# Attention kernel: score chunks ten heads ahead in place of eleven, with the rows of maxima and the norms moved in the order

### What is the reference?

```
pre = silu(h @ Wpre + bpre)
logits = einsum('bnc,bmc->bnm', pre, pre) / sqrt(128)
q, k, v = (h @ Wq), (h @ Wk), (h @ Wv)            # 16 heads of 8
score = einsum('bhnd,bhmd->bhnm', q, k) / sqrt(8)
attn = softmax(pi[0] * logits[:, None] + score)   # over m
out = einsum('bhnm,bhmd->bhnd', attn, v)
```

### What was edited?

LEAD, the number of heads by which the score chunks run ahead of the recomputation, goes from 11 to 10. The front stage so has 40 chunks in place of 44, and the last block still has chunks beside its heads 0 to 5 in place of 0 to 4. The maxima of heads 8 to 15 are complete one head later, after head 5, and those of heads 0 to 7 of the following block after head 13. Their rows are turned later too: after step 13 (head 6, second step) in place of step 11, and after step 29 (head 14, second step) in place of step 28. The step at which they are awaited stays. The second turn of the block before's results (`pe_norm(1)`) and its norm come one head earlier, and the two query projections and value projections of block 0 at steps 8 to 11 in place of 12 to 15.

```diff
--- before.py
+++ after.py
@@ -34,7 +34,7 @@
 ROWS = 6 * DH
 CROW = ROWS
 PREV = 64
-LEAD = 11
+LEAD = 10
 FRONT_CHUNKS = 4 * LEAD
 HALF_SELECTS = 2 * (HEADS - 2)
 TURN_AT, PRE_AT, EXP_AT, ROWS_AT = (16, 18), (22, 25), 27, 34
@@ -502,7 +502,7 @@
                 mm = pe.transpose(psum[:, MISC, g * P:(g + 1) * P], av_sb[:, g, k * P:(k + 1) * P], ident[:, :])
             mm.then_inc(nT_done, 1)
 
-        FIRST_TASKS = (0, 1, 2, 3, 4, 5, 6, 7, 12, 13, 14, 15)
+        FIRST_TASKS = tuple(range(12))
 
         def project_half(pe, b, half, bank, w, done):
             pe.matmul(psum[:, bank, :], w, hT[b][:, half * CH:(half + 1) * CH], start=True,
@@ -534,11 +534,11 @@
                 else:
                     pe.wait_ge(l_evac, 8)
                 project_half(pe, 1, half, MISC, w_dh[:, 1, :], k_mm)
-            elif step < 14:
+            elif step < 10:
                 if half:
                     pe.wait_ge(q_out1, 1)
                 else:
-                    pe.wait_ge(cT_evac, 2)
+                    pe.wait_ge(k_out1, 2)
                 project_half(pe, 1, half, MISC, w_dh[:, 0, :], q_mm)
             else:
                 if half:
@@ -623,24 +623,21 @@
                         pe_norm(pe, 0)
                     if first and step in FIRST_TASKS:
                         pe_first_task(pe, step)
-                    if h == 5 and st == 1:
+                    if h == 5 and st == 1 and not first:
+                        pe.wait_ge(norm_done, t * 2 - 1)
+                        pe_norm(pe, 1)
+                    if h == 6 and st == 1:
                         if first:
-                            pe.wait_ge(k_out1, 2)
+                            pe.wait_ge(v_out[1], 2)
                         else:
-                            pe.wait_ge(norm_done, t * 2 - 1)
+                            pe.wait_ge(norm_done, t * 2)
                         pe_max_rows(pe, blk, 1)
-                    if h == 6 and st == 1 and not first:
-                        pe.wait_ge(cT_evac, t * 2 + 2)
-                        pe_norm(pe, 1)
                     if h in (10, 11) and not last:
                         if h == 10 and st == 0:
-                            if first:
-                                pe.wait_ge(v_out[1], 2)
-                            else:
-                                pe.wait_ge(norm_done, t * 2)
+                            pe.wait_ge(cT_evac, t * 2 + 2)
                         if t + 2 < BLOCKS:
                             pe_logits(pe, following(following(blk)), 2 * (h - 10) + st)
-                    if h == 14 and st == 0 and not last:
+                    if h == 14 and st == 1 and not last:
                         pe.wait_ge(l_evac, min(t + 3, BLOCKS) * 4)
                         pe_max_rows(pe, following(blk), 0)
 
@@ -694,8 +691,8 @@
                         dve_max_chunk(dve, ahead, ah, c)
                     if ah % 8 == 7:
                         dve_max_parts(dve, ahead, ah // 8)
-                if h in (4, 6) and not first:
-                    dve_norm(dve, before(blk), (h - 4) // 2)
+                if h in (4, 5) and not first:
+                    dve_norm(dve, before(blk), h - 4)
 
         def sp_block(sp, blk, last=False):
             t, b, i = blk
```

### What did one profiled run look like?

One profiled execution on the slowest core, in us unless ns is written; L12 is line 12 of the kernel. 1 busy time (PEld: TensorE's weight loads), 2 busy tenths in 40 slices (PEclk: granted clock), 3 DMA queues, 4 the chain that ended last, 5 costly groups with the idle time before them and its releaser, 6 DMA issues.

```text
span 638.0 us, 13144 instructions
## 1 busy us (share of the span) xinstructions
PE 572.4 (90%) x5199; PEld 306.5 (48%) x5199; DVE 448.0 (70%) x1338; ACT 360.2 (56%) x442; POOL 106.2 (17%) x119
## 2 busy tenths in 40 slices
PE   5799989999999997999999999999998659888970
PEld 4343645555454453545545545555544355337830
DVE  6688686898788786878978978999803686322323
ACT  3566767667766764676776676666694213123420
POOL 6610088701000040000000000000000000710045
PEclk9999999999999999999999999999998957899995
DMA  4411013004242444101101020010057000113323
GB/s 103 103 53 41 7 64 124 26 14 64 26 78 42 55 84 135 37 2 40 37 2 41 2 38 28 12 40 19 10 188 207 1 0 2 49 50 94 104 63 103
DMA packets 45124, 34.90 MB, mean 55 GB/s; under 512 B 4712, under 2 KB 41832, under 8 KB 44968
## 3 DMA queue, kind: packets, MB, share of 16 engines
q1 hardware_dynamic: 37368, 22.10, 13.4%
q0 software_dynamic: 2768, 9.61, 6.7%
q10 hardware_dynamic: 4928, 2.36, 1.3%
HBM read 22.92 MB, written 10.49 MB: 52 GB/s over the span
## 4 chain that ended last, share of the span: by engine, by line
PE 68%; DVE 11%; DMA 8%; issue 4%; ACT 3%; SPq 2%; POOL 2%; POOLq 0%; ACTq 0%; DVEq 0%
PE psum L599 13%; PE psum L494 13%; PE psum L403 9%; PE psum L413 8%; DMA qz<-q_parts 5%; PE psum L370 5%; DVE junk L423 3%; PE psum L922 2%; PE psum L1418 2%; POOL kd L836 2%; ACT work L664 2%; PE psum L857 2%; PE psum L849 2%; PE psum L380 2%; PE psum L508 2%
## 5 line engine op out<-in xcount | busy, mean ns | idle before, releaser
L423 DVE CUSTOM_DVE_ANT_0 junk<-psum,logits 128x512 bf16<-128x512 f32 x512 | 341.0, 691 | 73.7 <-PE psum L403 38.5
L664 ACT ACTIVATE work<-psum 128x1024 f32<-128x1024 f32 x256 | 251.5, 1021 | 103.6 <-PE psum L599 102.9
L599 PE MATMUL psum<-qd,kd 128*128 128x256 bf16 x1024 | 156.0, 273 | 0.6 <-DMA qd<-cT 0.2
L494 PE MATMUL psum<-work,v_aug 128*9 128x256 f32 x2048 | 152.9, 381 | 0.0
L599 PEld LDWEIGHTS psum<-qd,kd 128*128 128x128 bf16 x1024 | 98.6, 98 | 51.0 <-issue 14.0
L403 PE MATMUL psum<-kd,qz 128*128 128x512 bf16 x286 | 109.0, 383 | 11.0 <-DMA qz<-q_parts 5.9
L413 PE MATMUL psum<-kd,qz 128*32 128x512 bf16 x904 | 89.5, 386 | 5.3 <-DVE row_max L423 5.3
L494 PEld LDWEIGHTS psum<-work,v_aug 128*9 128x9 f32 x2048 | 51.6, 91 | 43.8 <-issue 5.0
L403 PEld LDWEIGHTS psum<-kd,qz 128*128 128x128 bf16 x286 | 27.8, 97 | 63.6 <-DVE row_max L423 40.6
L413 PEld LDWEIGHTS psum<-kd,qz 128*32 128x32 bf16 x904 | 23.6, 95 | 46.6 <-DVE row_max L423 19.2
L816 POOL MEMSET work<- 128x128 f32 x1 | 0.2, 209 | 255.3 <-PE psum L494 255.3
(11 more groups left out here) (202 smaller groups left out, 517.3 us busy)
## 6 DMA issues: line engine op xcount, KB each, us to landing
qd<-q_parts SPq DMA_DIRECT2D x24, 96.0 KB
sorted_tokens<-zero_rows POOLq DMA_DIRECT2D x8, 256.0 KB, 10.0
kd<-L_ffn_gate_up_proj SPq DMA_DIRECT2D x1, 2048.0 KB, 11.5
kd<-sorted_tokens SPq DMA_DIRECT2D x8, 256.0 KB, 2.7
expert_outputs<-kd ACTq DMA_DIRECT2D x8, 256.0 KB, 2.3
qd<-q_parts SPq DMA_DIRECT2D x24, 64.0 KB
k_parts<-kd POOLq DMA_DIRECT2D x6, 256.0 KB, 2.8
kd<-k_parts POOLq DMA_DIRECT2D x6, 256.0 KB, 8.2
```

The costliest lines, as they stand in the source:

```text
L423: dve.tensor_tensor_reduce(out=junk[:, c % 2, :], in0=psum[:, S1B + c % 2, :], in1=logits[:, t % 2, nt, half * CH:(half + 1) * CH], scale= ...
L494: mm = pe.matmul(avp[32 * j:32 * j + DH + 1, g % 2, :], v_aug[:, vb, m, g * GH + j, :], probs[:, g % 2, j, m, :], start=(m == 0), stop=(m ...
L599: mm = pe.matmul(s2p[:, m, :], kd[:, b, h, keys], qd[:, h, :], start=False, stop=True, skip_group_check=True)
L664: act.activation(probs[:, g % 2, h % GH, 4 * st:4 * st + 4, :], s2p[:, 4 * st:4 * st + 4, :], ACT.Exp).then_inc(exp_done, 1)
```

### How fast was the old version?

| what | before |
| --- | --- |
| median of 3 runs | 640.34 us (638.73 to 649.8) |
| profiled execution, its time and its span | 639.77 us, 638.0 us |
| granted TensorE clock, mean of the span | 0.961 |
| TensorE matmul busy | 572.4 us, 90% |
| VectorE busy | 448.0 us, 70% |
| ScalarE busy | 360.2 us, 56% |
| chain of work that ended last | TensorE 68%, VectorE 11%, DMA 8% |
| first matmuls of block 4 and of block 5 (L380) in the chain of waits | 291.17 us, 343.89 us |
| one head of a middle block in the chain of waits | 2.82 us |
| one plain score chunk (L403) of the front stage, in the chain of waits | mostly 0.22 us |
| one score chunk on VectorE (L423, mean) | 691 ns |

### What happened to the run time?

Run time went up by 3.4%.

The kernel after takes 662.25 us (median of 6 runs, 661.04 to 667.29), the kernel before 642.1 us beside it. The ratio is 1.0337, with a 95% interval of 1.0288 to 1.0385: 3.4% slower. The profiled execution has a span of 661.4 us against 638.0 us, 23.4 us more.

The account below looks back on a forecast made before the run. TensorE, with no idle time in a middle block, was taken to bound the kernel, so waits add. 10 + 8.4 + 2 + 0.8 - 1.5, about 20 us on 640, gave 660 us, range 650 to 668.

Parts of the forecast that it names:

- That nothing absorbs a wait in the blocks: Middle block: one head's pieces fill TensorE's 2.82 us, so whatever TensorE must wait for is added to the time.
- The wait at step 0: End of a block: rows had no slack, the copy begins 1.5 us later; TensorE waits about 1.4 us at 7 ends, 10 us.
- The wait at step 16: Middle of a block: rows come at 318.1, head 8 began at 316.91; 1.2 us in 7 blocks, 8.4 us; last block 2 us more.
- The DMA's time: Rows of maxima: a DMA lands 1.84 us after its issue, as in the last block; 4.3 us from copy to landing.
- The front stage: Front stage: loses four chunks, at 0.22 us of TensorE and 0.69 us of VectorE each, saving 1 to 2.8 us.
- the last block, 0.8 us longer: Last block: gets back the four chunks that the front stage loses, for about 0.8 us.
- That VectorE's reductions and the norms only change heads and cost what they did: In the blocks: the norms and VectorE's reductions move to other heads at unchanged cost, so they add nothing to the sum.

### Why was the prediction right?

The forecast was 660 us, from 650 to 668; measured are 662.25 us against 642.1 us. The main cause of the loss is the one it named. The rows of negated maxima, which four small DMAs carry to the recomputation, were turned one step (step 29 in place of 28) and two steps (step 13 in place of 11) later, while the steps that need them, 0 and 16, stayed. With the change TensorE idles 23.5 us for them in 15 waits; before, 0.25 us, in the last block. With both turns put one step earlier and the lead of ten heads kept, the kernel took 640.88 us, a ratio to before of 0.9997 (0.9962 to 1.0033). With the late turns and the old lead of eleven it took 676.28 us. So the place of the turn costs the time, and the shorter lead by itself does not: what it costs in block 0 and what it gives back in blocks 2 and 3 about cancel.

Point by point:

- **That nothing absorbs a wait in the blocks.** The prediction took one head's 2.82 us as filled with TensorE's work. It holds: blocks 1, 2 and 5 wait 2.5 us for the rows and take 55.4 us, where an undisturbed one took 52.7 us before.
- **The wait at step 0, 1.4 us at each of 7 block ends.** Measured are 1.15 to 1.17 us at six and 3.20 us at one, 10.1 us in all against 10 forecast. At the seventh, the end of block 3, the fourth DMA's landing took 2 us longer than elsewhere: issued at 296.61 us, it let TensorE go on at 300.45. Why is not shown; two other kernels with these late rows waited 3.1 and 3.2 us at the same place. So the sum was met partly by luck: six waits were 0.2 us shorter than forecast, and the seventh made up for them. Turning these rows one step earlier gave 9.4 us back (652.83 us in place of 662.25).
- **The wait at step 16, 1.2 us in each of 7 blocks and 2 us more in the last.** Measured are 1.36 us in five of them, 1.85 and 2.04 us in two, and 2.68 us in the last: 13.4 us against 10.4 forecast, the term that was most undersized. In a middle block TensorE was ready 3.1 us after the copy began, as forecast, but from copy to matmul it took 4.47 us in place of 4.3. Turning these rows a step earlier as well gave another 12 us (640.88 in place of 652.83).
- **The DMA's time.** The forecast took 1.84 us from the last issue to the landing from the one place before where it was exposed. The chain of waits after has 1.75 us at step 0 and 1.83 to 1.84 us at step 16, at most of these places; the longest were 3.79 us at the end of block 3 and 3.23 us in the middle of block 0. The Trainium skill, DMA: Bandwidth & Descriptors, under "Latency and other measured facts", speaks of a fixed cost of about 2 us for a DMA, most of it the round trip of the receipt to the target memory; the trace agrees as to the size, with 1.75 to 1.84 us for transfers of 4 KB, and no run here shows which part the receipt has in it.
- **The front stage, 1 to 2.8 us shorter, and the last block, 0.8 us longer.** In the profiled executions the front stage ended 1.7 us sooner. With the same 40 chunks it ended at 62.6 to 63.0 us in three traces and at 64.6 us in a fourth, which alone has a stretch of 3.4 us at the lower clock there. Block 7 took 1.8 us more: its wait for the rows grew by 2.4 us, and the stretch at the lower clock that it had before, 1.6 us by the matmuls in it, is gone. That leaves about 1.0 us for its four more chunks.
- **That VectorE's reductions and the norms only change heads and cost what they did.** This step missed. In block 0 the reduction for heads 8 to 15 moved by a head to where GpSimd negates the keys; its subtraction took 6.28 us, and TensorE idled 5.31 us, against 1.81 and 2.35 us at the same place before. The prediction looked at a middle block only, where GpSimd is idle. Made in three pieces the negation held the subtraction up for 1.06 us only, but the next reduction then met a fill of 6.50 us, and the time was 660.99 us, no gain that can be told.
- **What the change gives back in blocks 2 and 3.** This was not in the sum at all. Before, the first chunk of the following block waited 1.40 us and 4.53 us for its queries, which were loaded while the keys of the second sequence were; with a lead shorter by one head the queries are wanted a head later, and neither wait is left. One head is 2.82 us, so this alone does not cover the 4.53 us: three other kernels with the lead of ten heads still waited 0.80, 1.39 and 1.72 us there. Block 3 took 57.48 us in place of 58.72 though it also waits 4.6 us for the rows, and 53.62 us with both turns a step earlier.
- **TensorE's clock.** Not in the sum either. Within the blocks the granted clock fell to the lower level (1.2 GHz) in two stretches before, 3.4 us in block 3 behind the wait of 4.53 us and 3.4 us in block 7, and in three after, 4.8, 3.4 and 3.4 us of TensorE's work behind waits of 5.31, 3.20 and 2.04 us. At half the speed, half the length of such a stretch is lost; the one in block 7 cost 1.6 us by the same matmuls at either level (6.80 us before, 5.17 us after).

The parts come near the profile's difference of 23.4 us: +23.3 for the rows (23.5 less 0.25), +3.0 for VectorE's stall (5.31 less 2.35), -5.9 for the queries, -1.7 for the front, about +1.0 for the chunks of the last block, and about +2.5 for the clock (an estimate: half of 11.6 us after, less half of 3.4 us and 1.6 us before). That is 22.2 us; the other 1.2 us are spread over the blocks and not assigned. The terms that the forecast had came to 22.6 us against about 20. The three that it left out, +3.0, -5.9 and +2.5 us, cancelled almost wholly. That was luck: without the 5.9 us that came back for the queries the kernel would by this estimate have taken about 668 us, the upper end of the range.

### What carries over to other kernels?

When a lead or a stage is moved, follow every product of it to its next reader and count the steps between, in us, against the time of its whole chain: turn, copy, issues and landing, here 4.3 to 4.5 us from the copy on, where TensorE was ready 3.1 us after the copy began. A wait with no slack is not seen in a profile, since it causes no idle time yet; it is seen when the landing (343.6 us here, worked out from the last issue at 341.77 us and 1.84 us to land) is laid beside the reader's start (343.73 us). Do this in the first and the odd blocks as well as in a middle one: GpSimd's work in block 0 and the late queries in blocks 2 and 3 made these behave otherwise.

### What did the runs show of the hardware?

- A small VectorE instruction can wait for a GpSimd one that runs beside it, though no semaphore joins them. The subtraction of 128x16 elements took 0.23 us alone, 6.28 us beside a GpSimd instruction of 7.98 us, and 1.06 us where that one was cut in three; the copy of 128x16 from f32 to bf16 took 0.20 us alone and 3.74 us beside a fill of 6.50 us, and ended as the fill did. The maxima of the chunks, which read one operand from PSUM, took 0.69 us beside either. The Trainium skill, SBUF — State Buffer, under "SBUF: two separate sides", has GpSimd share one pair of ports with some VectorE forms, among them one with two inputs from SBUF when the GpSimd one reads SBUF; whichever starts first holds the pair for its whole instruction. By that rule the subtraction, with two operands from SBUF and 0.05 us behind the negation, would wait until that ends, and the trace agrees but for 1.65 us: it ended at 94.56 us, the negation by the record at 96.21 us.
- TensorE's granted clock fell behind some of the waits and not behind others. In the kernel after it fell behind one of 2.04 us in block 6, one of 3.20 us in block 4 and during one of 5.31 us in block 0 (at 93.16 us, 2.01 us before TensorE went on), and not behind those of 1.15 to 1.85 us or the one of 2.68 us in block 7. Elsewhere the same sizes went the other way: with the negation in three pieces it fell behind a wait of 1.86 us in block 6 and not behind one of 3.08 us at the end of block 3, and with only the rows of heads 0 to 7 turned a step earlier it fell behind the 2.68 us in block 7. From the length of a wait alone it could not be told which would cost twice.
